# Matmuls of zeros into the summing banks, and a new merge of two tiles' steps, in a two-layer transformer kernel on eight cores

## The edit

It adds a step `fill` to the plan, written `*15`: so many matmuls of a 128 x 128 tile of bf16 zeros with 256 columns of ones, added (`start=False`) to the summing bank of a tile whose sum is not waiting to be read. TensorE alone does something there. There are 35 fills with 207 matmuls. The zeros are set by one more memset, and the fills wait, once, for the ones and for the summing banks to be cleared. In every step that takes a bank, the wait for the bank now comes first, ahead of the waits for data. And the plan is another merge of the same nine threads: each thread keeps its own order, but they are interleaved otherwise. For instance the maxima and sums of tile 0's cross-attention, the context's values `ctxv` 0 and the second context projection came amid tile 1's self-attention and now come behind it; tile 1's cross-attention came behind tile 0's first two `up` and now comes ahead of them; `load` steps and one `place` stand at other points of SP's queue; the last two `res` and `store` now take tile 0 first.

The new plan around the places where fills stand, and the code (the bank taken at the head of the loop replaces the same line in each step):

```diff
 PLAN = """
-s4 r1 s3 r2 s4 c1 s1 r1 s2 r6 s2 r1 l1 r1 c1 m4 l1 c1 m8 r1 m2 r1 a1 c1 a1 n1 c1 a2 m2 n1 a2 m2 a1 c1 m1 r1 n1 m1 a1
...
-a1 b1 a1 b3 c1 b1 a1 l1 b1 a1 b3 a1 b1 a1 b3 u2 b1 u4 a1 u2 b2 a2
+s2 *15 s2 r1 *12 s1 c1 s2 r2 s1 l1 *20 s2 r1 s2 l1 s2 r6 s2 m1 r2 *1 m1 *2 m1 r1 m1 c2 m1 *7 m2 *1 m1 *2 m1 r1 *2 m1
+*2 r1 m1 l1 a1 m1 c1 a1 m1 a1 m2 *7 m1 n1 *1 n1 a1 m1 *2 m1 a1 n1 l1 a3 n1 m1 a1 n1 a1 n1 a2 m1 a3 n1 c1 n1 c1 n1 r1
+n2 a1 n1 a1 n2 a2 n1 a1 n1 a3 n1 b1 n1 a1 b2 n1 a1 n2 b1 n1 b2 n1 b1 a1 b1 n1 b2 c1 b1 l1 n1 b2 n1 l1 a1 n1 b1 n2 b2
+n1 a1 n1 b2 n1 b1 n1 a1 b1 n1 c1 n1 b9 c1 b1 a1 b3 n1 a2 b19 l1 b5 a1 *3 m1 b1 m2 *5 b1 *1 m2 b2 c1 m1 *8 b1 m1 *5
+m1 b1 a1 l1 a1 b1 c1 a8 b1 *6 n3 *3 n1 *6 n3 *11 n1 a2 *8 a1 b1 *3 a1 c1 b1 l1 b5 a1 c2 b4 a1 *3 b1 a1 b1 a1 b1 a2
+b2 a1 *2 a1 b1 l1 a1 l1 a1 b1 a1 b3 m1 b1 m1 b1 m1 b1 m1 b1 *5 m1 c1 m2 *7 m1 *8 n3 *3 n1 a1 *4 n2 a2 c1 a1 n1 a1 *3
+n1 a4 b2 c1 l1 a2 b5 a2 b1 a1 b3 *6 b2 a2 b1 *27 b1 *6 u3 b1 u5 a1 b1 a1 b1
 """
@@ def merged():
+        if word[0] == "*":
+            out.append(("fill", int(word[1:]), len(out)))
+            continue
@@ build
+        zeros = sb("zeros", [P, P], BF16)
+        s_cleared = sem("o_cleared")
@@ def _(pe)
+            def add_zeros(dst, n):
+                once(s_ones3, 1)
+                once(s_cleared, 1)
+                for _ in range(n):
+                    pe.matmul(dst[:, 0:CH // 2], zeros[:, :], ones3[:, 0:P].unsqueeze(1).to_broadcast([P, 2, P]),
+                              start=False, stop=True, skip_group_check=True)
...
+            unread = set()
             for s in ORDER:
                 k = s[0]
+                if k == "fill":
+                    t = [t for t in range(NT) if t not in unread][0]
+                    add_zeros(ps_o[t], s[1])
+                if s in use:
+                    dst = take(s)
...
                     slot = nth[("exp",) + s[1:]] % NPROB
-                    after_read(pe, ("exp",) + s[1:])
                     if u == 0 and att != "sa":
                         pe.wait_ge(s_o[t], O_READ[("evac", "sa") if att == "ca" else ("res", 0)])
+                    after_read(pe, ("exp",) + s[1:])
...
@@ def _(dve)
+            link(dve.memset(zeros[:, :], 0.0))
             dve.memset(ones3[:, :], 1.0).then_inc(s_ones3, 1)
             dve.memset(minus_half[:, :], -0.5).then_inc(s_half, 1)
             for t in range(NT):
-                dve.memset(ps_o[t][:, :], 0.0)
+                link(dve.memset(ps_o[t][:, :], 0.0))
+            dve.memset(scratch[0:1, 30:31], 0.0).then_inc(s_cleared, 1)
```

More of the change, by code:

```diff
@@ L543, in _ @@
             pe.wait_ge(s_ident, 16)
+            unread = set()
             for s in ORDER:
                 k = s[0]
+                if k == "fill":
[3 more added lines that the diff above has]
+                    dst = take(s)
                 if k == "warm":
                     once(s_ones3, 1)
-                    dst = take(s)
                     for _ in range(s[1]):
@@ L569, in _ @@
                         pe.wait_ge(s_o[g], O_READ["res", 0])
+                        unread.discard(g)
                         src = x
@@ L748, in _ @@
                         mm.then_inc(s_pv, 1)
+                        unread.add(t)
                         continue
@@ L761, in _ @@
                     mm.then_inc(s_pv, 1)
+                    if u == len(exp_units(att, t)) - 1:
+                        unread.add(t)
                 elif k == "turn":
@@ L764, in _ @@
                     pe.wait_ge(s_o[t], O_READ["evac", att])
-                    dst = take(s)
+                    unread.discard(t)
                     for j in range(NHG):
@@ L800, in _ @@
                             mm.then_inc(s_sum[i], 1)
+                            unread.add(i)
         @block.vector
```

## The program it belongs to

```python
# layer 0 (biases everywhere; cos/sin rotary on q and k)
h = ln(x);  x = x + attn(h@wq, h@wk, h@wv, causal=True) @ wo      # self-attention "sa"
h = ln(x);  x = x + attn(h@wq, y@wk, y@wv, causal=False) @ wo     # cross-attention "ca"
h = ln(x);  x = x + gelu_tanh(h@fc1) @ fc2                        # 256 -> 1024 -> 256
# layer 1
a = attn(x@Wq.T, ctx@Wk.T, ctx@Wv.T, causal=True)                 # "la", no rotary
a = ln(a + x)
return gelu(a@W1.T) @ W2.T + a
```

## The kernel as it stood

| | us |
|---|---|
| median of 2 runs | 228.98 (227.94 to 230.02) |
| the profiled execution, its own time | 228.55 |
| its span on the slowest core, 1 | 226.8 |
| spans of the eight cores | 219.3 to 226.8 |
| TensorE busy on core 1 | 187.7 (83%) |
| weight loads | 118.0 (52%) |
| VectorE busy | 107.3 (47%) |
| ScalarE busy | 72.4 (32%) |

### Profiler output for the unedited kernel

The page is one execution under the profiler, slowest core; times in us unless marked ns, Lnnn a source line. Parts: engine busy times, 40 slices in busy tenths (PEclk is TensorE's granted clock), DMA queues, the critical chain, the costliest instruction groups (busy, mean ns, idle before and its releaser), DMA issues.

```text
span 226.8 us, 4121 instructions; the slowest of 8 cores (219.3 to 226.8 us)
## 1 busy us (share of the span) xinstructions
PE 187.7 (83%) x1577; PEld 118.0 (52%) x1577; DVE 107.3 (47%) x302; ACT 72.4 (32%) x141; POOL 29.9 (13%) x45
## 2 busy tenths in 40 slices
PE   3955799699999999998589989569995885559994
PEld 1332556156556566665367656347763654225673
DVE  2568676988898797702650420340027430710001
ACT  2037202421563545685211307211300265311120
POOL 1332547700210000000100001000000000150000
PEclk9999559859999999999855559965579698855899
DMA  4946395429031704330003011011001039000001
GB/s 113 256 159 141 96 240 136 138 81 261 31 96 20 213 5 123 134 91 7 3 12 104 0 32 44 15 46 27 0 0 52 19 68 298 13 0 0 3 0 46
DMA packets 15108, 17.70 MB, mean 78 GB/s; under 512 B 2076, under 2 KB 10348, under 8 KB 15084
## 3 DMA queue, kind: packets, MB, share of 16 engines
q1 hardware_dynamic: 15088, 17.43, 28.6%
HBM read 10.60 MB, written 0.26 MB: 48 GB/s over the span
## 4 chain that ended last, share of the span: by engine, by line
PE 67%; DVE 13%; DMA 6%; ACT 5%; issue 4%; SPq 2%; POOL 1%; DVEq 0%; POOLq 0%; ACTq 0%
PE ps_exp L783 14%; PE ps_o L797 8%; PE ps_o L758 7%; PE ps_exp L724 6%; PE ps_work L614 5%; PE ps_work L668 5%; DMA xkey<-in_xk 4%; PE ps_work L626 3%; PE ps_exp L541 3%; PE ps_work L584 2%; DMA Q_sa<-mrow 2%; DVE mcol L958 2%; PE ps_work L575 2%; POOL inverse_root L1119 1%; PE ps_work L637 1%
## 5 line engine op out<-in xcount | busy, mean ns | idle before, releaser
L1067 ACT ACTIVATE probs<-ps_exp 128x512 f32<-128x512 f32 (+1 forms) x60 | 33.0, 569 | 34.4 <-PE ps_exp L724 17.9
L783 PE MATMUL ps_exp<-hT_ln,w_up 128*128 128x128 f32 (+1 forms) x96 | 32.4, 487 | 0.0
L783 PEld LDWEIGHTS ps_exp<-hT_ln,w_up 128*128 128x128 f32 x96 | 22.2, 300 | 4.2 <-issue 0.9
L988 DVE TENSOR_TENSOR x<-x,ps_o 128x256 f32<-128x256 f32 x4 | 1.6, 420 | 46.8 <-PE ps_o L797 46.8
L947 DVE CUSTOM_DVE_ANT_0 ps_work<-ps_work,mask_wide 128x512 f32<-128x512 f32 x32 | 21.3, 710 | 4.4 <-PE ps_work L668 4.1
L1119 POOL TENSOR_TENSOR inverse_root<-variance_and_eps,minus_half 128x1 f32<-128x1 f32 (+1 forms) x8 | 5.4, 671 | 113.8 <-DVE variance_and_eps L922 113.8
L668 PE MATMUL ps_work<-KA,Q_sa 96*128 96x512 bf16 x48 | 19.1, 420 | 0.8 <-DVE mcol L947 0.3
L797 PE MATMUL ps_o<-w_down,hid 128*128 128x256 f32 x64 | 19.2, 459 | 0.0
L958 DVE TENSOR_REDUCE mcol<-ps_work 128x3 f32<-128x462 f32 (+1 forms) x24 | 12.9, 574 | 13.1 <-PE ps_work L670 12.7
L1075 ACT ACTIVATE hid<-ps_exp 128x512 f32<-128x512 f32 x8 | 4.8, 598 | 37.9 <-PE ps_exp L783 37.9
L797 PEld LDWEIGHTS ps_o<-w_down,hid 128*128 128x128 f32 x64 | 14.5, 233 | 3.1 <-issue 0.7
(11 more groups left out here) (131 smaller groups left out, 284.0 us busy)
## 6 DMA issues: line engine op xcount, KB each, us to landing
KA<-part SPq DMA_DIRECT2D x12, 256.0 KB, 4.5
Q_sa<-parts SPq DMA_DIRECT2D x24, 64.0 KB, 2.0
w_up<-in_fc SPq DMA_DIRECT2D x2, 512.0 KB, 5.3
w_down<-in_fc SPq DMA_DIRECT2D x2, 512.0 KB, 4.5
w_down<-in_l1w SPq DMA_DIRECT2D x2, 512.0 KB, 6.5
w_up<-in_l1w SPq DMA_DIRECT2D x2, 512.0 KB, 5.7
KC<-parts SPq DMA_DIRECT2D x12, 80.0 KB, 3.7
Q_ca<-parts SPq DMA_DIRECT2D x12, 64.0 KB, 2.0
```

Of the source, the lines that this page charges most:

```text
L783: mm = pe.matmul(d, w_up[l][:, c, m * P:(m + 1) * P], src, start=False, stop=(c == KT - 1), skip_group_check=True)
L1067: act.activation(probs[:, n % NPROB, 0:w], bank(s)[:, 0:w], ACT.Exp, scale=SCALE).then_inc(free(s), 1)
```

## On the chip

Change in run time: -7.7%.

The changed kernel takes 210.12 us (median of 11), the kernel before beside it 227.53 (median of 10): 0.923 of its time, 95% interval 0.919 to 0.928. The forecast was 207.0, with 197 to 222 for its range.

The account below looks back on a forecast made before the run. Bounds: TensorE at half clock and VectorE's self-attention maxima. Stages end at 35.6, 94, 127.4, 152.1, 182.7 and 203.1 us; 2 for the slowest core gives 205.1, 1.75 beyond the span 206.85, so 207.0; range 197 to 222.

Parts of the forecast that it names:

- the whole 23.4: Whole kernel: the us that TensorE's low clock level costs, summed over its stretches, all to be gained if zeros hold the clock.
- zeros that do not hold the clock: Rival: matmuls behind the waits run at 0.50 as now and fills overrun; 234 us, at worst 243; chance 0.09.
- 80.7 and 14.3: Self-attention: VectorE's maxima end at 80.7 us; TensorE then needs 14.3 us for its remaining steps, to 94.
- the late `mrow` wait: Second attention: a 3.1 us wait for the row's DMA stays, as a 512 KB load still stands ahead in SP's queue.
- stage 4: Layer-0 MLPs: four `up`, four `down`, a projection, `wo` and uncovered steps, 24.7 us, to 152.1.
- I keep 2 of that: Slowest core: 6 us above its die's median before, put down to where its clock fell; 2 us kept, giving 205.1.
- else 1 us: Self-attention: six `place` issues for the second keys, some 4 us ahead of a row's DMAs, hide behind maxima or cost 1 us.
- The price of a zero: Fills: each added matmul of 256 bf16 columns takes 0.11 us, 22.8 in all, double at the low clock level.
- Their waits are longer than they: Cross-attention: fills of 8 (0.9 us) and 6 (0.7) lie beside waits of 3.9 and 7.8, gaining only through the clock.
- The late fall: Rival: the clock falls soon behind the `mrow` wait, fills overrun, joint `up` loses 4.2; 214.5 us on that core; chance 0.17.
- the merge uncovers more: Rival: tile 0's cross-attention loses its cover under tile 1's self-attention, costing more than the clock gives; 220 us; chance 0.12.
- A clock lowered by load: Rival: with all cores working without pause, something other than waiting lowers the clock in the `up` steps; 220 us; chance 0.02.

Follow-up runs that it names:

- both_waits_mended: Changed kernel with the load of the first half of the last `up` weights behind the row, and 16 more zero matmuls in the early `mrow` wait: 204.4 us, 0.912.
- mlp_behind_attention: Kernel before, no zeros, with only tile 0's layer-0 MLP moved behind tile 1's cross-attention: 228.32 us, beside 223.41 and 224.64 for the kernel before.
- keys_behind_row: Changed kernel with `place` of the second keys put behind the second row's DMAs on SP: 215.82 us, 0.949 of the kernel before.

## Afterwards

### Why the prediction came out where it did

*The level of the clock.* That nearly all of the gain comes through a held clock was right. Where the old order keeps 1.00 from end to end it stands at 202.2 to 203.1, so some 24 of the 26.3 us that core 1 gained (226.8 to 200.5) are the clock's; the prediction took 23.4.

*Who lifts the clock.* Here the prediction failed. It gave the whole 23.4 to the zeros and let the merge alone gain nothing: its rival, zeros that do not hold the clock, was to run "at 0.50 as now" and end at 234. With no zeros at all the kernel takes 216.36 at the median and 213.19 at the least. The step was to read `up` at 0.50 in the old order and keep that for the new one, though the new one puts tile 1's attention steps ahead of `up`. The 12.8 us of `up` (9.0) and `down` (3.8) come with the merge; the zeros give 7.7 on core 1, in the other stages. The sum did not ask who lifts the clock, so this miss does not show in the time.

*The sum.* 203.1 was forecast for a core at 1.00; cores 1, 3 and 4 show 200.3 to 200.5 (core 6, at 1.000 too, 202.5). Stage by stage the table's differences are -0.3, -1.2, -0.6, -0.1, -0.1 and -0.3. Two of them hide misses that nearly cancel. In self-attention the last maximum of TensorE and that of VectorE, on core 1, are

```profile
77.31 0.60 PE L683 MATMUL ps_work<-KA,Q_sa 96*128 96x512 bf16 x2
...
82.14 0.14 DVE L965 DVE_READ_ACCUMULATOR2_ANT mcol<- 128x1 f32 x1
```

VectorE ends at 82.3, not 80.7. TensorE then needs 14.6 us from its own last maximum (14.3 forecast), but it was 4.4 ahead of VectorE; the forecast's 80.7 and 14.3 make 95.0 where it has 94, which leaves some 1.0 for that lead. In the second attention the late `mrow` wait, which "stays" at 3.1, was 1.15 on core 1, and the stage still came out within 0.1: something else there took 2 more, and what it was stays open. The terms of stage 4 make 24.3, not 24.7; it measured 24.6.

*The slowest core.* "I keep 2 of that" should have been 8.1. The step is the second keys' place, ahead of a row's DMAs on SP, priced by its length ("else 1 us"): the wait is 1.42 to 2.35 us, but behind it the clock fell on three of eight cores, for 15 us on core 0. None of the rivals has this early fall. Two errors of opposite sign, -2.6 and +6.1, left 3.5 on the profiled execution (206.85 forecast, 210.4 measured); that the time came out so near is in part luck.

*The price of a zero.* 0.11 held (27 in 3.11). "Their waits are longer than they" held only just: doubled, the 62 of cross-attention cost 4.2 us more, and the 69 of the second attention up to 5.8.

*The rivals.* The late fall came on cores 2 and 7, behind waits of 2.29 and 2.98, but cost core 2 only 2.7, the longer wait included (203.2 against 200.5): the clock was back ahead of the joint `up`, which stood 1.27 apart on every core, so the 4.2 for it was not lost. That the merge uncovers more did not come: the stages' ends lie under the forecast. A clock lowered by load did not come either: eight cores stand at 0.99 to 1.00 in both_waits_mended with TensorE busy for 90% of the span. The Trainium skill (TensorE: Matmul & The Clock Gate, Part 1: The HAM clock gate) tells of a level of 13/16 with three dense cores on a die. No run here shows it.

### What to carry to other kernels

Read the granted clock at the start of each slow group of matmuls and ask what ran just ahead of it. Here another order of the steps and filler matmuls in the waits both mended it, and their gains did not add; that the order by itself does it is not sure, as mlp_behind_attention shows, and no filler but zeros against ones was tried. Price a wait of TensorE by the clock behind it, not by its length, and take the slowest of the cores, since one fall on one core sets the time. A small DMA that something waits for goes ahead of a large load in its queue; where the large one is needed as soon, cover the wait instead.

### What the runs showed of the hardware

Like waits, unlike clocks. The wait for `mrow` at 50 us in the changed kernel, on cores 5 and 2 (timeline):

```profile
50.27 0.38 PE L737 MATMUL ps_exp<-Q_sa,KA 98*128 98x128 bf16 x4 [1.43 <-DMA Q_sa<-mrow]
...
50.79 0.38 PE L737 MATMUL ps_exp<-Q_sa,KA 98*128 98x128 bf16 x4 [2.35 <-DMA Q_sa<-mrow]
```

Core 5 lost its clock behind 1.43 us, as did core 7 behind 1.44; core 2 kept it behind 2.35, as cores 4 and 6 did behind 2.22 and 2.26. So among waits from 1.4 to 2.4 us the length did not decide; behind those of 5.00 to 5.29 in keys_behind_row all eight cores lost it. The Trainium skill says (TensorE: Matmul & The Clock Gate, Part 1: The HAM clock gate) that the chip's look at the activity runs on by itself and does not start anew with a kernel. The eight cores do not speak against that; no run here shows when it looked.

And a TensorE that the profile calls busy did not always get its clock back: 15.00 of 15.00 us at 0.50 in attention steps on core 0 of the changed kernel, 12.00 of 12.00 in `up` on core 1 of mlp_behind_attention. What ended the first of these stretches is open.
